# Two layer norms in a row on the latents, computed as one with a combined scale

## What was changed

The second norm's mean is zero and its variance follows from that of the first: with v the variance of the rows, the first norm leaves v / (v + eps), so the product of both scales is (v + eps)^-0.5 * (v / (v + eps) + eps)^-0.5 = (v * (1 + eps) + eps^2)^-0.5. GpSimd computes this in place of the first scale, with an operation of its own for the two columns of the latents; VectorE writes `xz` straight from `xs` where it wrote `xhat` before. The second statistics, the second reciprocal root and the scaling from `xhat` are gone, as are their semaphores; `dve_cn`, the context's norm, keeps its place and now waits for the reciprocal root itself.

```diff
--- before.py
+++ after.py
@@ -113,13 +113,8 @@
 
         stat = sb("stat", [P, CT + QT, 6])
         mv = sb("mv", [P, CT + QT, 2])
-        stat2 = sb("stat2", [P, QT, 6])
-        mv2 = sb("mv2", [P, QT, 2])
         var = sb("var", [P, CT + QT])
         rstd = sb("rstd", [P, CT + QT])
-        var2 = sb("var2", [P, QT])
-        rstd2 = sb("rstd2", [P, QT])
-        xhat = sb("xhat", [P, QT, D])
         xz = sb("xz", [P, 2, QT, D])
         cn = sb("cn", [P, 2, CT, C])
         lnT = sb("lnT", [P, S])
@@ -250,9 +245,7 @@
         gqk_done = sem("gqk_done")
         stat1_done = sem("stat1_done")
         rstd1_done = sem("rstd1_done")
-        norm1_done = sem("norm1_done")
-        stat2_done = sem("stat2_done")
-        rstd2_done = sem("rstd2_done")
+        cn_done = sem("cn_done")
         xz_done = sem("xz_done")
         xb_done = sem("xb_done")
         prep_pe = sem("prep_pe")
@@ -350,7 +343,8 @@
         def load_rows(sp, n):
             q = par(n)
             if not isinstance(n, int):
-                held(sp, (norm1_done, lin(n, 2, 2 - 4)),
+                held(sp, (cn_done, lin(n, 1, 1 - 2)),
+                         (xz_done, lin(n, 1, 1 - 2)),
                          (xb_done, lin(n, 1, 1 - 2)))
             sp.dma_start(xs[q][:], x_v[:, bass.ds(lin(n, QT, 0), QT), :]).then_inc(rows_in[q], 16)
             sp.dma_start(cs[q][:], c_v[:, bass.ds(lin(n, CT, 0), CT), :]).then_inc(rows_in[q], 16)
@@ -432,10 +426,12 @@
             nc.gpsimd.tensor_tensor(rstd_, var_, neghalf[:, 0:w], ALU.pow).then_inc(own, 1)
 
         def pool_rstd1(p, n):
-            pool_rstd(p, n, var[:], rstd[:], mv, stat1_done, rstd1_done)
-
-        def pool_rstd2(p, n):
-            pool_rstd(p, n, var2[:], rstd2[:], mv2, stat2_done, rstd2_done)
+
+            held(p, (stat1_done, lin(n, 2, 2)))
+            nc.gpsimd.tensor_scalar(var[:, 0:CT], mv[:, 0:CT, 1], LN_EPS, None, ALU.add).then_inc(rstd1_done, 1)
+            nc.gpsimd.tensor_scalar(var[:, CT:], mv[:, CT:, 1], 1.0 + LN_EPS, LN_EPS * LN_EPS, ALU.mult, ALU.add).then_inc(rstd1_done, 1)
+            p.wait_ge(rstd1_done, lin(n, 3, 2))
+            nc.gpsimd.tensor_tensor(rstd[:], var[:], neghalf[:, 0:CT + QT], ALU.pow).then_inc(rstd1_done, 1)
 
         def pool_rstd3(p, m):
             pool_rstd(p, m, var3[:], rstd3[:], mv3, stat3_done, rstd3_done)
@@ -510,8 +506,6 @@
             if not last:
                 pool_rms(p, n, 0)
                 pool_rms(p, n, 1)
-            if ahead:
-                pool_rstd2(p, f)
             if ahead:
                 pool_xb(p, f)
             if not first:
@@ -542,14 +536,12 @@
                 ins = nc.gpsimd.memset(mbias[q][:, M:NK], 0.0)
             ins.then_inc(zeroed, 1)
             pool_rstd1(p, 0)
-            pool_rstd2(p, 0)
             p.wait_ge(zeroed, 2)
             p.wait_ge(ld_const, LOADED)
             pool_xb(p, 0)
             pool_rms(p, 0, 0)
             pool_rms(p, 0, 1)
             pool_rstd1(p, 1)
-            pool_rstd2(p, 1)
             pool_xb(p, 1)
 
             region_v = sorted_rows[0:E * REGION, :].rearrange("(e r) c -> r e c", r=REGION)
@@ -582,7 +574,8 @@
 
         def dve_stats(v, n):
             wait(v, rows_in[par(n)], part_of(n, 2, 32, 32))
-            wait(v, norm1_done, lin(n, 2, 0))
+            wait(v, cn_done, lin(n, 1, 0))
+            wait(v, xz_done, lin(n, 1, 0))
             for t in range(QT):
                 nc.vector.bn_stats(stat[:, CT + t, :], xs[par(n)][:, t, :])
             for t in range(CT):
@@ -593,44 +586,24 @@
                 ins = nc.vector.bn_aggr(mv[:, t, :], stat[:, t, :])
             ins.then_inc(stat1_done, 1)
 
-        def dve_stats2(v, n):
-            v.wait_ge(norm1_done, lin(n, 2, 1))
-            wait(v, xz_done, lin(n, 1, 0))
-            for t in range(QT):
-                ins = nc.vector.bn_stats(stat2[:, t, :], xhat[:, t, :])
-            ins.then_inc(stat2_done, 1)
-            held(v, (stat2_done, lin(n, 2, 1)))
-            for t in range(QT):
-                ins = nc.vector.bn_aggr(mv2[:, t, :], stat2[:, t, :])
-            ins.then_inc(stat2_done, 1)
-
-        def dve_xhat(v, n):
+        def dve_cn(v, n):
 
             q = par(n)
-            v.wait_ge(rstd1_done, lin(n, 2, 2))
-            wait(v, xz_done, lin(n, 1, 0))
-            for t in range(QT):
-                ins = nc.vector.tensor_scalar(xhat[:, t, :], xs[q][:, t, :], mv[:, CT + t, 0:1],
-                                              rstd[:, CT + t:CT + t + 1], ALU.subtract, ALU.mult)
-            ins.then_inc(norm1_done, 1)
-
-        def dve_cn(v, n):
-
-            q = par(n)
+            v.wait_ge(rstd1_done, lin(n, 3, 3))
             wait(v, prep_pe, lin(n, 8, 2 - 16))
             for t in range(CT):
                 ins = nc.vector.tensor_scalar(cn[:, q, t, :], cs[q][:, t, :], mv[:, t, 0:1],
                                               rstd[:, t:t + 1], ALU.subtract, ALU.mult)
-            ins.then_inc(norm1_done, 1)
+            ins.then_inc(cn_done, 1)
 
         def dve_xz(v, n):
 
             q = par(n)
-            v.wait_ge(rstd2_done, lin(n, 2, 2))
+            v.wait_ge(rstd1_done, lin(n, 3, 3))
             wait(v, prep_pe, lin(n, 8, 1 - 16))
             for t in range(QT):
-                ins = nc.vector.tensor_scalar(xz[:, q, t, :], xhat[:, t, :], mv2[:, t, 0:1],
-                                              rstd2[:, t:t + 1], ALU.subtract, ALU.mult)
+                ins = nc.vector.tensor_scalar(xz[:, q, t, :], xs[q][:, t, :], mv[:, CT + t, 0:1],
+                                              rstd[:, CT + t:CT + t + 1], ALU.subtract, ALU.mult)
             ins.then_inc(xz_done, 1)
 
         def dve_prep(v, n, step):
@@ -809,14 +782,12 @@
                 dve_prep(v, n, 5)
             dve_den(v, b, 1)
             if ahead:
-                dve_xhat(v, f)
+                dve_xz(v, f)
             dve_o(v, b, 1)
             if not last:
                 dve_ss(v, n, 1)
                 dve_keys(v, n, 0)
             dve_max(v, b, 3)
-            if ahead:
-                dve_stats2(v, f)
             dve_den(v, b, 2)
             if not last:
                 dve_keys(v, n, 1)
@@ -827,8 +798,6 @@
                 dve_prep(v, n, 7)
             if not first:
                 dve_top(v, m)
-            if ahead:
-                dve_xz(v, f)
             if not last:
                 dve_max(v, n, 0)
                 dve_centre(v, n)
@@ -843,10 +812,8 @@
                 nc.vector.memset(hT_hi[q][96:HP + 1, :].bitcast(F32), 1.0)
                 nc.vector.memset(hT_lo[q][96:HP + 1, :].bitcast(F32), 0.0)
             dve_stats(v, 0)
-            dve_xhat(v, 0)
-            dve_stats2(v, 0)
+            dve_xz(v, 0)
             dve_cn(v, 0)
-            dve_xz(v, 0)
             v.wait_ge(ld_const, LOADED)
             v.sem_inc(x_free, 1)
             nc.vector.tensor_tensor(gqk[:], col["qn_g"], col["kn_g"], ALU.mult).then_inc(gqk_done, 1)
@@ -863,11 +830,9 @@
             dve_keys(v, 0, 0)
             dve_keys(v, 0, 1)
             dve_prep(v, 0, 7)
-            dve_xhat(v, 1)
-            dve_stats2(v, 1)
+            dve_xz(v, 1)
             dve_cn(v, 1)
             dve_max(v, 0, 0)
-            dve_xz(v, 1)
             dve_centre(v, 0)
             dve_body(v, 0, first=True)
             with v.Fori(0, 3) as i:
@@ -1137,7 +1102,7 @@
                 for t in range(QT):
                     ins = nc.tensor.transpose(bank_[:, t * P:(t + 1) * P], xz[:, q, t, :], eye[:])
             if step == 1:
-                t_.wait_ge(norm1_done, lin(n, 2, 2))
+                t_.wait_ge(cn_done, lin(n, 1, 1))
                 for t in range(CT):
                     ins = nc.tensor.transpose(bank_[0:C, t * P:(t + 1) * P], cn[:, q, t, :], eye[:])
             if step in (2, 3):
```

## The computation

```python
def _layernorm(x, axis=-1, eps=1e-05):
    m = jnp.mean(x, axis=axis, keepdims=True)
    v = jnp.var(x, axis=axis, keepdims=True)
    return (x - m) / jnp.sqrt(v + eps)

def layernorm(x, g, b):                      # in the attention, LN_EPS = 1e-5
    mu = jnp.mean(x, axis=-1, keepdims=True)
    var = jnp.mean((x - mu) ** 2, axis=-1, keepdims=True)
    return (x - mu) * jax.lax.rsqrt(var + LN_EPS) * g + b

# x (8, 256, 128), ctx_768 (8, 512, 96)
def _L0_xattn_ref(x, latents, mask, ...):
    xn = layernorm(x, ln_x_g, ln_x_b)
    ln = layernorm(latents, ln_l_g, ln_l_b)
    q = ln @ Wq.T
    kv = jnp.concatenate([xn @ Wkv.T, ln @ Wlkv.T], axis=1)
    # 2 heads of 64, RMS norm of q and k, masked softmax over 768 keys
    ...
    return out @ Wo.T + bo

x = x + _L0_xattn_ref(ctx_768, _layernorm(x, axis=-1), mask_BxS2_bk0, ...)
x = x + _L0_ffn_ref(_layernorm(x, axis=-1), ...)
```

## Where the time went without the edit

| | |
|---|---|
| times of three executions | 375.89, 385.42, 388.58 us |
| median | 385.42 us |
| profiled execution | 377.0 us, span 375.1 us |
| mean granted TensorE clock | 0.889 |
| busy: TensorE, VectorE, GpSimd, ScalarE | 285.3, 248.7, 178.0, 155.6 us |
| chain that ended last | TensorE 60%, VectorE 12%, issue 12%, DMA 6%, GpSimd 4% |
| both layer norms of the latents on VectorE, one 128x128 operation | 337 and 344 ns |

### Profiler output for the unedited kernel

The page is one execution under the profiler, slowest core; times in us unless marked ns, Lnnn a source line. Parts: engine busy times, 40 slices in busy tenths (PEclk is TensorE's granted clock), DMA queues, the critical chain, the costliest instruction groups (busy, mean ns, idle before and its releaser), DMA issues.

```text
span 375.1 us, 7218 instructions
## 1 busy us (share of the span) xinstructions
PE 285.3 (76%) x1677; PEld 223.2 (60%) x1678; DVE 248.7 (66%) x852; ACT 155.6 (41%) x360; POOL 178.0 (47%) x246
## 2 busy tenths in 40 slices
PE   0738989979989799897997984039998989898400
PEld 0524756757657576665675763028887978787400
DVE  5367677987888879888586443617776757576213
ACT  0423637545475454654453341104453535454200
POOL 3168342738657487474664516611333434344312
PEclk9966999999999999999698695559999999999855
DMA  5603501305014040030310100011121211211064
GB/s 159 181 0 102 142 2 46 86 0 157 3 29 127 0 145 12 14 108 0 77 45 0 31 1 21 22 46 31 46 56 44 60 49 49 53 50 35 8 205 130
DMA packets 24021, 22.26 MB, mean 59 GB/s; under 512 B 7354, under 2 KB 20532, under 8 KB 24000
## 3 DMA queue, kind: packets, MB, share of 16 engines
q1 hardware_dynamic: 21344, 16.72, 16.4%
q0 software_dynamic: 2656, 5.30, 4.5%
HBM read 15.66 MB, written 6.80 MB: 60 GB/s over the span
## 4 chain that ended last, share of the span: by engine, by line
PE 60%; DVE 12%; issue 12%; DMA 6%; POOL 4%; SPq 2%; ACT 2%; DVEq 1%; POOLq 0%; ACTq 0%
PE O_ps L1196 9%; PE S_ps L1174 9%; PE O_ps L1323 6%; PE S_ps L1304 5%; PE M L1147 4%; PE M L1153 3%; PE S_ps L1175 3%; PE Ta L1183 3%; PE Tb L1187 2%; PE Ta L1304 2%; PE Tb L1304 2%; DMA kvq<-results 2%; POOL rms L497 2%; PE O_ps L1324 2%; PE M L1295 2%
## 5 line engine op out<-in xcount | busy, mean ns | idle before, releaser
L574 POOL DMA_INDIRECT results<-kvq x39 | 38.3, 983 | 74.0 <-DVE kvq L949 74.0
L1004 ACT ACTIVATE prob<-sm,negmax 128x768 f32<-128x768 f32 x32 | 30.0, 937 | 72.7 <-DVE negmax L680 68.6
L1196 PEld LDWEIGHTS O_ps<-kvq,pT 128*128 128x128 f32 x384 | 49.5, 204 | 10.6 <-issue 8.5
L1196 PE MATMUL O_ps<-kvq,pT 128*128 128x64 f32 x384 | 52.2, 290 | 3.6 <-DVE o_sb L697 2.3
L680 DVE CUSTOM_DVE_ANT_0 sm<-S_ps,mbias,nrq 128x768 f32<-128x768 f32 x32 | 32.4, 1013 | 23.2 <-PE S_ps L1175 16.6
L482 POOL DMA_INDIRECT sorted_rows<-rows_out,pos x32 | 33.1, 1033 | 14.4 <-issue 7.2
L1102 ACT ACTIVATE pT<-S_ps 128x342 f32<-128x342 f32 x39 | 17.8, 457 | 52.4 <-PE Ta L1304 37.0
L1174 PE MATMUL S_ps<-kT,qT 64*128 64x512 f32 x64 | 38.0, 675 | 0.9 <-DVE kT L650 0.9
L1323 PE MATMUL O_ps<-w_parts,hT_hi 115*128 x117 | 33.3, 353 | 4.1 <-DVE kvq L949 2.8
L1323 PEld LDWEIGHTS O_ps<-w_parts,hT_hi 115*128 115x128 f32 x117 | 22.4, 191 | 9.7 <-issue 8.1
L497 POOL TENSOR_TENSOR rms<-ssf,neghalf 128x8 f32<-128x8 f32 x16 | 27.2, 1699 | 1.3
(11 more groups left out here) (183 smaller groups left out, 731.1 us busy)
## 6 DMA issues: line engine op xcount, KB each, us to landing
w_in<-in_w SPq DMA_DIRECT2D x8, 342.0 KB
w_last<-in_w_last SPq DMA_DIRECT2D x8, 342.0 KB
kvq<-sorted_rows SPq DMA_DIRECT2D x39, 65.0 KB, 1.9
cs<-in_ctx SPq DMA_DIRECT2D x8, 192.0 KB, 4.8
w_in<-in_w SPq DMA_DIRECT2D x8, 172.5 KB
kvq<-results SPq DMA_DIRECT2D x2, 640.0 KB, 5.2
sorted_rows<-pad_row POOLq DMA_DIRECT2D x8, 130.0 KB, 4.5
xs<-in_x SPq DMA_DIRECT2D x8, 128.0 KB, 3.7
```

What stands on the lines that cost most here:

```text
L574: nc.gpsimd.indirect_dma_start(out=results[:, :], out_offset=bass.IndirectOffsetOnAxis(ap=xt[q].bitcast(U32)[:, D + 1:ROW], axis=0), in_=y ...
L1004: nc.scalar.activation(prob[q][:], sm[q][:], ACT.Exp, bias=negmax[:, q:q + 1], scale=-1.0, accum_out=den[:, q:q + 1]).then_inc(prob_ready, 1)
L1196: ins = nc.tensor.matmul(O_ps[:, 0:DH], pT[q][:, j * P:(j + 1) * P], kvq[par(b)][:, j, D + h * DH:D + (h + 1) * DH], start=(j == 0), stop= ...
```

## Measured

New time over old: 1.0565, so slower.

The changed kernel takes 401.56 us (median of 4, 397.62 to 405.35) where the kernel before takes 381.28 us (median of 4, 375.89 to 388.58): a ratio of 1.0565, with a 95% interval of 1.0487 to 1.0643. It is slower by some 20 us, though it does less. A ratio in this text compares only executions within 1.5% of the fastest of each kernel on the same chip (here 397.62 and 397.98 us with 375.89 and 377.14 us), since some executions ran at a lower granted clock, so it is not the ratio of the medians.

The account below looks back on a forecast made before the run. The prediction took TensorE and VectorE to alternate on the attention stage's path. Its terms, 0.9 + 0.5 - 0.7, gave about 0.7 us won, under 1% of 385; it forecast 383.5 us, between 375 and 388.

Parts of the forecast that it names:

- Steady passes: about 0 on VectorE: Attention's steady passes: removing the second statistics only lengthens the key scaling's wait for GpSimd's RMS power; about 0 per pass.
- 0 to 0.2 us in each pass: GpSimd's added operation, 0.24 us, ahead of the reciprocal root for router normalisation; over seven passes, say 0.7 us lost.
- Second batch: here it pays, 0.9 us, plus 0.5 us in the first pass: Second batch's scaling some 4 us earlier, transposes fill TensorE's 1.87 us idle time: 0.9 us won, about 0.5 in first pass.
- The strongest way to the slower side: Added GpSimd operation and hand-over fall fully on the path, 0.4 us per pass, early gain not kept; about 388 us.

## Review

### Why the prediction was wrong

The forecast was 383.5 us and no change beyond 2%; the kernel took 401.56 us and is 5.65% slower. Two steps failed. The sum let the steady passes lose 0.7 us for one more small GpSimd operation; from the second pass on they lost 16.1 us (11.2 in six passes, 4.9 in the last). And it let the second batch's earlier scaling win 1.4 us; the second pass began 3.77 us later.

**The main cause.** TensorE was granted the lower clock for about 131 us in place of 83 us, and with the same 1677 matmuls it was busy for 22.2 us more (307.5 for 285.3 us), while VectorE and GpSimd had less to do and ScalarE kept its 156 us. What brought it about is a reordering that the diff does not show as one: the two small GpSimd operations that fell away had held back the addition of the bias to x. Without them it starts 0.06 us ahead of VectorE's scaling of the keys, whose mean grows from 692 to 1115 ns, on the path to the last product of the pass. The kernel before, with both norms in full and only two things of the change on GpSimd (the variances in two operations, the bias addition right behind the RMS power), took 401.0 us; the changed kernel with that addition alone moved behind the router's distances took 383.5 us (ratio to before 1.0238); with the third norm's reciprocal root moved ahead of the first's as well, the ratio was 1.0085 (0.9967 to 1.0203). So these runs show that this order on GpSimd brings the falls of the clock about; by which gap of TensorE it does so is not shown.

**"Steady passes: about 0 on VectorE."** Right for what was removed: the second statistics were hidden behind the wait for the GpSimd power, which grew from 0.16 us to 0.88 us when they went. What failed is a step that was not taken: what starts earlier on GpSimd when its queue gets shorter, and what it then collides with. The trace of before held the warning. A 128x2 variance on GpSimd took 0.73 us beside the key scaling where one without company took 0.24 us, and the bias addition, beside the context's scaling, lengthened that from 1.05 to 1.45 us in every second pass.

**"0 to 0.2 us in each pass" for the added GpSimd operation.** The mechanism was right and on the path; the size was 0.34 us in the pass compared. With the collision (0.53 us) the full-clock pass became 24.55 us for 23.65 us. Passes alternate between two kinds; the other kind, in which the addition of the bias had run beside the context's scaling before, hardly moved (24.09 us for 24.07 or 24.35 us). So the pace alone explains 2.2 us of the 11.2 us lost in passes 2 to 7. The other 9.0 us are falls of the clock at the start of a pass: four for 12.2 us, where before had one for 3.2 us.

**The term that was missing: the clock.** The sum took the path's durations as fixed. In this kernel TensorE is on 60% of the chain, and its granted clock changes with its own activity. In the changed kernel it fell behind the gaps of pass after pass; a pass at the full clock took 24.1 to 24.55 us and one with a fall 27.3 to 27.4 us, and the last one lay at the lower clock throughout (27.82 for 22.90 us). Six useless transposes per pass in TensorE's gap of 1.56 us brought the changed kernel to 384.9 us, with the last pass at the full clock in 18.23 us. The strongest way to the slower side was put at 388 us because it counted only waits. The clock also was in the data: the executions of the kernel before range from 373.42 us at a mean clock of 0.897 to 388.53 us at 0.861. That spread was taken for noise around the answer; it was the size of what the clock can do.

**"Second batch: here it pays, 0.9 us, plus 0.5 us in the first pass."** The idle time of 1.87 us did go, and the second pass began 3.77 us later. The earlier transposes left a gap of 0.85 us afterwards, where TensorE waited for the exponential at 33.3 us, and the clock stayed low until about 43 us instead of 35 us. With the scaling put back where it stood, beside the two moves on GpSimd, the clock rose at 35 us again and the second pass started at 56.8 us; but the whole took 388.1 us, with falls in the next two passes. So at the second pass this term had the wrong sign, and its worth to the end of the kernel is not settled.

**What stays open.** Which gaps make the clock fall. Idle time alone does not sort them: in the 10 us ahead of a pass's start TensorE was idle for 2.56 us twice in the kernel before, and the clock held once and fell once. The changed kernel, idle for 2.4 to 2.5 us there, lost it every time from 109 us on. Nor does the length of a pass: full-clock passes of 24.0 to 24.3 us with the root moved alone went with falls (395.0 us), those of 23.7 to 24.1 us with the bias addition moved alone with none up to 202 us. In the changed kernel, and in the kernel before with the two things of the change on GpSimd, the falls came 27.3 to 27.4 us apart, at the same place of the pass; in the others they came at changing places. The Trainium skill (TensorE: Matmul & The Clock Gate, Part 1) states that a monitor gates the clock by how busy TensorE has been, and that its window runs free of the kernel. The changing places agree with that. A pass that, lengthened by its fall, meets the window at the same place again would keep falling; this is argued from the even spacing, not shown.

### What to carry to other kernels

Work taken out of an engine's queue is also a move of everything behind it: list what now starts earlier there and what it runs beside, above all GpSimd against VectorE operations that read two SBUF tensors. Where TensorE is on most of the chain, price a change at both clocks: if a gap more per pass could cost a fall of the clock, the risk is that of a fall (3 us here, in a pass of 24 us) times the passes, not that of the gap. And if the executions of the kernel before differ by several per cent, look at their granted clocks before taking the spread for noise.

### What the runs showed of the hardware

- A VectorE tensor_tensor with two SBUF inputs (128x512, 0.69 us) took 1.22 us when a GpSimd tensor_tensor of 0.73 us had started 0.06 us ahead of it; when the VectorE operation was first, it was a GpSimd tensor_scalar of 128x2, 0.24 us elsewhere, that took 0.73 us.
- TensorE's clock fell from 2.4 to 1.2 GHz at 111 us of the changed kernel, in the second microsecond of a pass; in the 10 us ahead of that pass TensorE was busy for 7.62 us, with no gap above 1.56 us. It rose again after some 6 us of unbroken work; in the last pass (218.83 to 246.65 us) TensorE was busy for 27.30 of 27.82 us, all of it at 1.2 GHz.
- Adding 42 matmuls to the changed kernel took its median from 401.56 to 384.88 us.
